# Six of sixteen W_out blocks normalised out of PSUM, W_proj read in another order into twelve places, and the last projection block in halves

### What is the reference?

```python
# x: (2, 8192, 1024)
h = einsum('bsd,ed->bse', x, W_in) + b_in          # 1024 -> 1024
s_t = s_{t-1} * decay + B_p * h_t;  y_t = C_p * s_t   # scan over the sequence
a = layernorm(einsum('bse,fe->bsf', y, W_out) + b_out) * gamma + beta
x = layernorm(x + a)
# FFN, f = 4096, rank 16; the fake quantisation needs max|W| of the whole matrix first
Wq = clip(round(W / scale), -128, 127) * scale,  scale = max|W| / 127
g = gelu(x @ Wq_fc.T + b_fc + 2 * (x @ A_fc.T) @ B_fc.T)
o = g @ Wq_proj.T + b_proj + 2 * (g @ A_proj.T) @ B_proj.T
out = layernorm(x + o)
```

### What does the change do?

- `NDIR` goes from 4 to 6: blocks 0 to 5 are normalised out of PSUM. Blocks 6 and 7 are evacuated last, stay in `lnr[2]` and `lnr[3]`, and are normalised from there. Blocks 8 to 15 go by way of DRAM. The order is `EORD`.
- The evacuation of a block out of PSUM is done in two halves of 512 columns, each with its own count.
- The residual inputs of blocks 4 and 5 get places of their own in `ybuf[2]`. The order of SyncE's queue between W_out and the projection is new, and so are the orders of TensorE, ScalarE, VectorE and GpSimd there.
- Pieces of W_proj: octave 0 instead of 2 is the last to be read, into `wpj[0]` instead of `wpj[2]`; octave 2 is read early into `wpj[0]` and read again whole into `wpj[2]`. The twenty chunks go to twelve places instead of eight, and nine of them are asked for ahead of the last piece, instead of four.
- In the folding of W_proj the low-rank matmul of chunk m + 2 stands ahead of the projection matmuls of chunk m, not behind them.
- The last block of the projection is computed, added, stored half by half (`proj_last`, `final_last`).

```diff
...
-NDIR, NHALF = 4, 8
...
-PLACES = [0, 1, 2, 3, 4, 5, 6, 7, 0, 1, 2, 3, 4, 5, 6, 7, 2, 3, 4, 5]
+NDIR, NHALF = 6, 8
+EORD = [8, 9, 10, 11, 12, 13, 14, 15, 6, 7]
...
+PLACES = [10, 11, 8, 9, 6, 7, 0, 1, 3, 2, 5, 4, 10, 11, 8, 9, 6, 7, 10, 11]
 AGAIN = {12 + n: (s, PLACES[:n].count(s)) for n, s in enumerate(PLACES)}
...
-PORD = [(7, 1), (6, 1), (5, 1), (4, 0), (3, 1), (0, 0), (1, 1), (2, 2)]
+PORD = [(7, 1), (6, 1), (5, 1), (4, 0), (3, 1), (2, 0), (1, 1), (0, 0)]
...
+        rre += [gat(f"rre{8 + i}", [128, D], F32, ybuf[2 + i // 2], 4096 * (i % 2)) for i in range(4)]
...
+        XS = [0, 1, 0, 1, 4, 5, 0, 1] + [2, 3] * 4
...
+        xplace = lnr + [gat(f"x{4 + i}", [128, D], F32, ybuf[2], 4096 * i) for i in range(2)]
+        xsl = lambda b: xplace[XS[b]]
...
+        esl = lambda j: lnr[2 + j % 2]
+        osl = lambda b: esl(EORD.index(b)) if b < NHALF else o0
...
+                    elif b in (4, 5):
+                        q.wait_ge(e_full, 8)
...
                 def spill_o(b):
-                    q.wait_ge(e_free, b - NDIR + 1)
-                    q.dma_start(out=ospill[b], in_=esl(b)[:]).then_inc(d_os[b % 2], 16)
+                    j = EORD.index(b)
+                    q.wait_ge(e_free, 2 * j + 2)
+                    q.dma_start(out=ospill[b], in_=esl(j)[:]).then_inc(d_os[j % 2], 16)
                 def load_o(b):
-                    if b < NHALF:
-                        q.wait_ge(d_os[b % 2], 16 * ((NB - NDIR) // 2))
-                    if os_nth(b):
-                        q.wait_ge(l_add, b - 1 if b < NHALF else b)
-                    q.dma_start(out=osl(b)[:], in_=ospill[b]).then_inc(d_o[os_no(b)], 16)
+                    j = EORD.index(b)
+                    q.wait_ge(d_os[j % 2], 16 * (j // 2 + 1))
+                    if b > NHALF:
+                        q.wait_ge(l_add, b)
+                    q.dma_start(out=o0[:], in_=ospill[b]).then_inc(d_o, 16)
...
-                        q.wait_ge(e_full, NB - NDIR)
+                        q.wait_ge(e_full, 2 * len(EORD))
...
-                        q.wait_ge(k_free, fold_end[6 if s == 0 else 7])
+                        q.wait_ge(k_free, fold_end[6])
...
-                spill_o(13)
                 spill(3)
-                spill_o(14)
+                spill(4)
                 spill_o(15)
+                load_x(7)
+                spill(5)
                 load_p(0)
-                load_o(4)
-                load_o(5)
-                load_x(5)
-                load_p(1)
-                spill(4)
-                load_o(6)
-                load_p(2)
-                load_x(6)
-                load_p(3)
-                spill(5)
-                load_o(7)
-                load_p(4)
-                load_x(7)
-                load_p(5)
-                spill(6)
-                q.wait_ge(l_add, 7)
-                load_again(18)
-                load_p(6)
-                spill(7)
-                q.wait_ge(l_add, NHALF)
-                load_again(19)
                 load_again(12)
                 load_again(13)
+                load_p(1)
+                q.wait_ge(d_sp[4], 16)
+                q.wait_ge(l_zb, 6)
+                q.wait_ge(d_sp[5], 16)
+                load_again(14)
+                load_again(15)
+                spill(6)
+                load_p(2)
+                spill(7)
+                load_p(3)
+                q.wait_ge(l_add, NHALF)
+                load_again(16)
+                load_again(17)
+                load_p(4)
+                load_again(18)
+                load_again(19)
+                load_p(5)
+                q.wait_ge(t_full, NHALF)
+                load_again(20)
+                load_p(6)
+                q.wait_ge(d_sp[0], 16 * 3)
+                q.wait_ge(l_zb, NHALF)
+                load_a(0)
+                q.wait_ge(d_sp[1], 16 * 3)
+                load_a(1)
                 load_p(7)
-                q.wait_ge(d_sp[0], 16 * (NHALF // 2))
-                q.wait_ge(l_zb, NHALF - 1)
-                load_a(0)
-                q.wait_ge(d_sp[1], 16 * (NHALF // 2))
-                q.wait_ge(l_zb, NHALF)
-                load_a(1)
-                q.wait_ge(t_full, NHALF)
-                load_again(15)
+                q.wait_ge(k_free, 32)
+                q.wait_ge(d_p[2], 16)
+                q.dma_start(out=rawp[2][:].rearrange("p c n -> p (c n)"), in_=wpjP[2]).then_inc(d_p[2], 16)
                 q.wait_ge(s_la, 4)
-                load_again(14)
-                load_again(17)
+                load_again(21)
+                load_again(22)
                 q.wait_ge(f_full, fcg(1, 0))
-                load_again(16)
+                load_again(23)
                 q.dma_start(out=bpb[:], in_=bpj.broadcast_to([128, D])).then_inc(d_bp, 16)
-                for i in range(20, NFCH):
+                for i in range(24, NFCH):
                     load_again(i)
-                q.wait_ge(h_free, 27)
+                q.wait_ge(h_free, 30)
                 load_x(8)
-                q.wait_ge(h_free, 28)
                 load_x(9)
-                q.wait_ge(h_free, 31)
+                q.wait_ge(h_free, 24)
                 load_o(8)
                 q.wait_ge(h_full, NFCH)
                 q.dma_start(out=gbc2[:], in_=gam.broadcast_to([128, D])).then_inc(d_gb2, 16)
...
                 load_o(15)
                 spill(15)
-                for b in range(8, NB):
+                for b in range(8, NB - 1):
                     store(b)
                     if b + 2 < NB:
                         load_a(b + 2)
-                for s in range(2):
-                    q.wait_ge(d_out[s], 16 * (NB // 2))
+                for h in range(2):
+                    q.wait_ge(e_out, NB + h)
+                    q.dma_start(out=yout[128 * NB - 128:128 * NB, 512 * h:512 * h + 512],
+                                in_=lnr[(NB - 1) % 2][:, 512 * h:512 * h + 512]).then_inc(d_out[(NB - 1) % 2], 16)
+                q.wait_ge(d_out[0], 16 * (NB // 2))
+                q.wait_ge(d_out[1], 16 * (NB // 2 + 1))
...
                         t.wait_ge(d_wout, 16)
                         t.wait_ge(c_bsp, 1)
                         t.wait_ge(d_idb, 48)
-                    if b < NDIR:
-                        po = pO[b % 2]
-                        if b >= 2:
-                            t.wait_ge(l_add, b - 1)
-                    else:
-                        po = pE
-                        if b == NDIR:
-                            t.wait_ge(f_free, WG)
-                        else:
-                            t.wait_ge(e_free, b - NDIR)
+                    po = pO[b % 2] if b < NDIR else pE
+                    if 2 <= b < NDIR:
+                        t.wait_ge(l_add, b - 1)
+                    if b == EORD[0]:
+                        t.wait_ge(f_free, WG)
                     for h in range(2):
+                        if b in EORD[1:]:
+                            t.wait_ge(e_free, 2 * EORD.index(b) + h - 1)
                         t.matmul(po[:, 512 * h:512 * h + 512], onb[:], bsp[:, 512 * h:512 * h + 512],
                                  start=True, stop=False)
                         for e in range(NCH):
...
                     q, j = FCORD[n // 4], n % 4
                     if n < 2:
-                        t.wait_ge(l_add, n + 3)
+                        t.wait_ge(l_add, n + 5)
                     else:
...
+                def proj_last(b):
+                    r_wait(b)
+                    for h in range(2):
+                        for n in range(NFCH):
+                            mm = proj_mm(b, h, 4 * FCORD[n // 4] + n % 4, n == 0, n == NFCH - 1)
+                        mm.then_inc(r_full, 1)
                 for n in range(-1, NT):
                     w_in(n)
-                for b in (0, 4, 1, 5, 6, 2, 7, 8):
+                for b in (0, 8, 1, 9, 10, 2, 11):
                     w_out(b)
                 trans(0)
-                for b in (3, 9, 10):
-                    w_out(b)
+                w_out(12)
+                w_out(3)
                 maxima(0)
                 trans(1)
-                w_out(11)
-                w_out(12)
+                w_out(13)
+                w_out(4)
+                w_out(14)
+                trans(2)
+                w_out(5)
                 t.wait_ge(s_la, 2)
                 t.wait_ge(d_lb, 16)
+                w_out(15)
                 fold_fc(0)
                 fold_fc(1)
-                w_out(13)
+                w_out(6)
                 fold_fc(2)
                 fold_fc(3)
-                trans(2)
-                w_out(14)
-                fold_fc(4)
-                fold_fc(5)
-                w_out(15)
-                fold_fc(6)
-                fold_fc(7)
                 trans(3)
+                w_out(7)
+                for n in range(4, 8):
+                    fold_fc(n)
+                trans(4)
+                trans(5)
                 for p in range(2, 8):
                     for m in range(4):
```

(157 more changed lines are left out.)

2 lines of the change are left out of this document (1 added, 1 removed).

### What did one profiled run look like?

The page is one execution under the profiler, slowest core; times in us unless marked ns, Lnnn a source line. Parts: engine busy times, 40 slices in busy tenths (PEclk is TensorE's granted clock), DMA queues, the critical chain, the costliest instruction groups (busy, mean ns, idle before and its releaser), DMA issues.

```text
span 749.8 us, 8712 instructions; the slowest of 8 cores (742.8 to 749.8 us)
## 1 busy us (share of the span) xinstructions
PE 638.4 (85%) x2914; PEld 280.5 (37%) x2914; DVE 342.2 (46%) x385; ACT 285.0 (38%) x345; POOL 162.4 (22%) x186
## 2 busy tenths in 40 slices
PE   1898599978773578389899999999799999999995
PEld 0343234433221234123344444444344444444442
DVE  0678699733584596378787300323331123000132
ACT  1365362356644564096304662002465001443000
POOL 5300003321012200030056360222331032100030
PEclk9999889999887789599999999999999999999998
DMA  8999998325756459436835510112320111100111
GB/s 124 201 257 253 240 299 299 150 95 189 233 184 264 169 177 267 174 111 220 249 142 188 178 64 1 57 76 93 130 96 29 56 57 59 54 1 1 56 57 56
DMA packets 21217, 105.07 MB, mean 140 GB/s; under 512 B 2739, under 2 KB 2867, under 8 KB 18358
## 3 DMA queue, kind: packets, MB, share of 16 engines
q1 hardware_dynamic: 19446, 94.03, 36.5%
q0 software_dynamic: 1728, 10.49, 8.9%
HBM read 91.93 MB, written 23.07 MB: 153 GB/s over the span
## 4 chain that ended last, share of the span: by engine, by line
PE 61%; DMA 17%; issue 7%; DVE 7%; ACT 6%; POOL 1%; DVEq 0%; POOLq 0%; SPq 0%; ACTq 0%
PE pO L731 27%; PE pF L715 22%; DMA rawq<-wfcQ 5%; PE pF L651 5%; DMA xr<-xTt 4%; PE pF L625 4%; DMA rawp<-wpjP 4%; DVE samax L1023 2%; PE pO L651 2%; ACT rawq L877 2%; DMA lnr<-ospill 2%; DVE wpj L1077 1%; DVE wfc L1068 1%; DMA lnr<-xtok 1%; ACT lnr L849 1%
## 5 line engine op out<-in xcount | busy, mean ns | idle before, releaser
L715 PE MATMUL pF<-ybuf,wfc 128*128 128x512 bf16 x1024 | 237.4, 391 | 6.5 <-ACT G L898 4.4
L731 PE MATMUL pO<-wpj,G 128*128 128x512 bf16 x1024 | 227.0, 379 | 7.5 <-DVE wpj L1077 6.3
L898 ACT ACTIVATE G<-pF,sv,sscal 128x512 bf16<-128x512 f32 x128 | 99.0, 775 | 239.6 <-PE pF L715 239.6
L715 PEld LDWEIGHTS pF<-ybuf,wfc 128*128 128x128 bf16 x1024 | 102.3, 100 | 134.1 <-issue 22.2
L731 PEld LDWEIGHTS pO<-wpj,G 128*128 128x128 bf16 x1024 | 97.8, 98 | 133.8 <-issue 20.9
L1132 DVE SCALAR_TENSOR_TENSOR lnr<-pO,sscal,lnr 128x1024 f32<-128x1024 f32 x16 | 20.5, 1283 | 207.1 <-PE pO L731 207.0
L625 PE MATMUL pF<-xr,win 128*128 128x512 bf16 x320 | 77.5, 407 | 30.4 <-DMA win<-winE 16.2
L504 POOL TENSOR_TENSOR lnr<-lnr,bbc 128x1024 f32<-128x1024 f32 x16 | 38.4, 2405 | 108.6 <-DMA lnr<-xtok 108.6
L625 PEld LDWEIGHTS pF<-xr,win 128*128 128x128 bf16 x320 | 32.8, 104 | 74.7 <-issue 42.8
L1068 DVE SCALAR_TENSOR_TENSOR wfc<-rawq,pO 128x1024 bf16<-128x1024 f32 x32 | 38.6, 1216 | 22.0 <-PE pO L682 21.5
L999 DVE TENSOR_TENSOR_SCAN srb<-decay,carry,ub 128x512 f32<-128x512 f32 x32 | 43.2, 1350 | 8.5 <-ACT ub L836 4.9
(11 more groups left out here) (87 smaller groups left out, 453.7 us busy)
## 6 DMA issues: line engine op xcount, KB each, us to landing
rawq<-wfcQ SPq DMA_DIRECT2D x8, 2048.0 KB, 36.4
rawp<-wpjP SPq DMA_DIRECT2D x8, 2048.0 KB, 9.8
lnr<-xtok SPq DMA_DIRECT2D x16, 512.0 KB, 4.5
aspill<-lnr SPq DMA_DIRECT2D x16, 512.0 KB, 3.7
rre<-wpjP SPq DMA_DIRECT2D x16, 512.0 KB, 7.0
lnr<-aspill SPq DMA_DIRECT2D x16, 512.0 KB, 3.3
yout<-lnr SPq DMA_DIRECT2D x16, 512.0 KB, 2.6
ospill<-lnr SPq DMA_DIRECT2D x12, 512.0 KB, 3.1
```

The costliest lines, as they stand in the source:

```text
L715: mm = t.matmul(fb(n), qdst(q)[:, k, 128 * m:128 * m + 128], ybuf[tt][:, k, :], start=(k == 0), stop=(k == NCH - 1))
L731: return t.matmul(pO[b % 2][:, 512 * h:512 * h + 512], G[:, gslot(m), 128 * (b % 4):128 * (b % 4) + 128], pdst(m)[:, 512 * h:512 * h + 512 ...
L898: s.activation(G[:, p, :], fb(n), AF.Gelu, bias=col(C_BFC, m), scale=sscal[:, 1:2]).then_inc(f_free, 1)
```

### How long did it take before?

| what | value |
|---|---|
| time, median of 3 runs | 750.61 us (750.51 to 751.11) |
| the profiled execution | 751.29 us; span of its slowest core 749.8 us |
| PE busy, whole span | 638.4 us (85%) |
| DVE / ACT / POOL busy, whole span | 342.2 / 285.0 / 162.4 us |
| 108 to 190 us (W_out) | PE busy 70.98, DVE 51.90, ACT 41.26 us; DMA share 0.53 |
| 190 to 215 us | PE busy 20.30, DVE 14.50, ACT 15.95 us; DMA share 0.73, 242 GB/s |
| 215 to 289 us (folding W_fc, first FFN tile) | PE busy 44.70, DVE 55.41, ACT 39.71 us; DMA share 0.58, 205 GB/s |
| 289 to 320 us | PE busy 15.29, DVE 11.56, ACT 6.31 us; DMA share 0.69, 201 GB/s |
| 320 to 372 us (folding W_proj, projection of blocks 0 and 1) | PE busy 44.84, DVE 40.16, ACT 37.20 us; DMA share 0.59, 191 GB/s |
| 280 to 300 us | DMA share 0.97, 261 GB/s |
| 400 to 520 us and 600 to 700 us | PE busy all of it |
| DMA packets, whole span | 105.07 MB |

### What was predicted before the run?

With TensorE busy nearly throughout from 400 us, only VectorE's chain from about 189 to 370 us could shrink, limited by W_proj's bytes. Terms 20 + 6 + 1.3, or 27 us less, gave 724 us, range 714 to 736 us.

### Did it help?

Change in run time: -5.7%.

After the change the kernel takes 708.61 us, the median of 4 runs (707.43 to 709.69), beside 750.86 us for the kernel before on the same chip. The ratio is 0.9434 with a 95% interval of 0.9414 to 0.9453: about 42 us, or 5.7%, less. The forecast was 724 us, with a range of 714 to 736 us. In some executions the cores of one die or of both run at a lower granted clock and take some per cent longer; all times and ratios in this document are of the others, and each ratio is to the kernel before as measured beside it.

A forecast was written before the change was run, and what follows sets the result against it.

The forecast's parts named there:

- one of VectorE for GpSimd: Between W_out and the end of folding W_proj: 15.5 us of reciprocal-root waits go; with the ospill wait about 25 us.
- the prediction counted 20 us: Pieces of W_proj: the last piece lands at about 286 us instead of 307.7 us, counted as 20 us.
- The 12.66 us reload of a spilled block: Chain after W_out: no norm reads from DRAM there, so this wait goes; with the GpSimd waits about 25 us.
- the term for W_out: W_out stage: shorter evacuations against two more norms ahead of the first fold, counted 0, 4 us either way.
- the premise that the time can only come from behind the end of W_out at 189 us: Whole kernel: time can only come between W_out's end, about 189 us, and the end of folding W_proj, about 370 us.
- The maximum of W_proj cannot come earlier than its bytes: Pieces of W_proj: 25 to 27 MB at 250 to 265 GB/s take 95 to 105 us from 189 us.
- The folding of W_proj: Folding stage: about 0.15 us for each of 32 chunks and 2 us of late chunks go, counted 6 us.
- The end: Kernel's end: half the last addition and half the statistics run under the last matmuls, 1.3 us.
- The way to the other side: Queue order delays W_proj pieces, last landing at 312 us or later: about 755 us; slower by over 0.2% given 0.04.
- the 250 to 265 GB/s that the prediction took as full: Loads of W_proj after W_out: the rate of a full DMA stretch, used to time 25 to 27 MB.

### Why was the prediction wrong, and where it was right?

The direction was right, the size was not: 724 us was forecast, in a range of 714 to 736 us, and 708.6 us measured, against 750.9 us before. About 42 us went instead of 27.

**Two waits of nearly equal worth make up most of the gain: one of VectorE for GpSimd, which the prediction had seen, and one of TensorE for ScalarE in W_out, which it had not.** The first: before the change, the reciprocal root of one block stood in GpSimd's order behind the bias addition of the next, which waited for an input from DRAM. VectorE waited 15.5 us for two such roots, and with it the maxima of W_proj and so the loads of its next pieces. With GpSimd's order alone changed in the kernel before, the time fell by 13.7 us (ratio 0.9818). The pieces stage, from the issue of the first piece of W_proj to the maximum of the last, went from 118.9 to 104.0 us. With the whole change it was 95.0 us, 23.9 us less than before, where the prediction counted 20 us.

The last 9 us go with less work and shorter waits of VectorE (medians of the cores). Two norms instead of four are left in the stage, and its busy time fell from 77.8 to 73.5 us. Its waits for the low-rank matmuls of W_fc fell from 7.4 to 4.2 us, for the roots from 1.4 us to none, and for pieces from 19.3 to 18.1 us. In the changed kernel the residual inputs of blocks 6 and 7 are also early: GpSimd's last bias addition of the stage ran at 173.74 us, ahead of the first root at 181.70 us. So there either the order or the early inputs would have removed the wait, and no run separates them. The 12.66 us reload of a spilled block, which the prediction also removed, ran beside the load of the first piece before (from 189.44 us, with the first maximum at 200.97 us), and no run removes it alone.

**The step that failed is the term for W_out, "I count 0, with 4 us either way", and with it the premise that the time can only come from behind the end of W_out at 189 us.** The first piece of W_proj was asked for 14.0 us earlier, which is nearly all of the 15 us by which the forecast missed. The prediction set the shorter copies against two more norms and did not look at what TensorE waited for there. TensorE was the bottleneck of that stage (70.98 us busy of 82) and waited 10.2 us in eight waits for ScalarE to copy a block out of PSUM (118 to 189 us, kernel before):

```profile
PE pF L648 <- ACT lnr L849: 10.2, 8, 3.4
```

The new order puts blocks that are normalised in PSUM between blocks that are copied, and copies ten instead of twelve. With the maxima between the scans put back in their old places, so that the scan ends as late as before, the W_out stage (from the end of the scan to the first piece) took 57.8 us instead of 71.3 us, and these waits were none. The other 3 us are, on the slowest core before, nine matmuls that took 1.7 us longer behind the longest wait, at a granted clock of 0.53 of full speed, and 1.6 us in which the first piece stood in the queue behind the spill of the last copied block. The two more norms cost little. VectorE had 30 us of idle time in the stage (51.90 us busy of 82), and TensorE's waits for norms were 1.5 us in that run. The halves are a small part: with blocks copied whole again the stage stayed at 64.8 us (64.9 us with halves), and the time was about 2.6 us higher, at the edge of what the runs resolve. How the 13.5 us divide between the order of the blocks, the two copies less and the new place of the piece in the queue stays open.

**A part that the prediction left out carried little.** The change also moves six maxima of W_fc between the scans to later places, to where their data has landed. The scan ended 7.7 us earlier. Undone in the changed kernel, this moved the first piece of W_proj by only 1.6 us, and made alone in the kernel before it saved 3.5 us. In the changed kernel the first norm of W_out waits for its residual input, which lands at 112.7 us. Most of the 14.0 us are thus not a gift of the scan.

**"The maximum of W_proj cannot come earlier than its bytes" gave a good number for a wrong reason.** The estimate of 95 to 105 us for 25 to 27 MB met 96 us for 25.5 MB at 266 GB/s. But with 4.7 MB moved out of this stage it shortened by 1.8 us only, while the rate fell to 211 GB/s. The trace points to the chain of load, maximum and next load into the same place, with loads of 9.8 to 15.5 us in the chain of waits, and to VectorE's own work of 73.5 us in these 95.0 us, which stands between the maxima. No run changed either of the two alone. The Trainium skill, "DMA: Bandwidth & Descriptors", Specifications, gives about 358 GB/s as the limit of HBM for one core, by which 25.5 MB would take an estimated 71 us. No stage of this length came near it here: the pieces stage ran at 266 GB/s, and 44 us within it at 309 GB/s with a DMA share of 0.96.

**The folding of W_proj was sized right.** Forecast were 6 us (its two terms, 0.15 us for each of 32 chunks and 2 us of late chunks, are 6.8), measured 5.5 us for the stage from the last maximum to the last fold. With the low-rank matmul put behind the projection matmuls again, and the early chunks kept, this stage took 57.3 us instead of 52.6 us, and the time was about 4.5 us higher. So 4.7 us are the order, as forecast (4.8 us), and under 1 us is left for the early chunks, for which 2 us were forecast; VectorE still waited 1.62 us for a late one at 324.94 us.

**The end was sized right as well.** Forecast were 1.3 us. On the slowest cores, from the end of the last matmul to the end of the span it took 8.3 us before (741.5 to 749.8) and 6.8 us after (700.2 to 707.0), 1.5 us less. No run undid this part alone. The last addition and statistics, on the timeline of the kernel after, are a little over half as long as before (1.29 and 1.30 us):

```profile
700.27 0.75 DVE L1185 SCALAR_TENSOR_TENSOR lnr<-pO,sscal,lnr 128x512 f32<-128x512 f32 x1 [5.36 <-PE pO L749]
701.12 0.69 DVE L1188 BATCH_NORM_STATS2 st6f<-lnr 128x6 f32<-128x512 f32 x1
```

The way to the other side, in which spills and re-reads ahead of the pieces delay them, did not happen. With nine of the re-reads moved behind the last piece, the pieces stage was 1.8 us shorter only, and the time was not told apart (ratio 0.9450, 0.9434 with them in place).

Corrected, the sum is 14.0 for the earlier first piece, 23.9 for the pieces, 5.5 for the folding and 1.5 for the end, less 1.2 for a slightly longer stretch between the last fold and the last matmul: 43.7 us from medians of cores and the slowest core mixed, against 42 us measured.

### What carries over to other kernels?

In a program of in-order engines, look for a short operation that stands behind a long wait it does not need: two roots of 0.57 us behind additions that waited for DRAM cost 13.7 us, and moving them ahead gave it back. When a change reorders a stage, read what the bottleneck engine of that stage waits for before counting the stage as zero. That an estimate by bytes fits the measured time does not show that bytes bind; take bytes out and see if the time moves.

### What did the runs show of the hardware?

The DMA share of a stage can be 0.83 at 266 GB/s without the bytes being what holds it: 4.7 MB less left the length of the stage the same within 2 us. Stretches went faster than the 250 to 265 GB/s that the prediction took as full: 309 GB/s from 210 to 254 us after the change, and up to 333 GB/s in a single slice of the page after.

```profile
210.00:254.00 44.00, 39.18 (x166) 16.93 (x169) 36.15 (x26) 28.77 (x32) 1.58 (x4) 0.90 0.96 309
```

VectorE's final scaling of a block, a tensor_scalar of 128x1024 in float32, took 0.81 us on the timeline of the kernel after at 332.62 us, and 2.76 us five microseconds later, while GpSimd ran an addition of 2.33 us:

```profile
332.62 0.81 DVE L1174 TENSOR_SCALAR lnr<-lnr,mv,rs 128x1024 f32<-128x1024 f32 x1 [1.23 <-POOL rs L545]
...
337.66 2.76 DVE L1174 TENSOR_SCALAR lnr<-lnr,mv,rs 128x1024 f32<-128x1024 f32 x1 [1.26 <-POOL rs L545]
```

```profile
337.53 2.33 POOL L517 TENSOR_TENSOR lnr<-lnr,bbc 128x1024 f32<-128x1024 f32 x1
```

The Trainium skill, "SBUF — State Buffer", Who interferes with whom, says that a tensor_scalar on VectorE can run in a mode that takes the port pair it shares with GpSimd, and that it and a GpSimd operation then block each other fully, the later one waiting for the earlier. The rows agree in the main: VectorE's operation began 0.13 us after GpSimd's and ended 0.56 us behind it, a little less than the 0.81 us that it takes alone.
